# Attention sums made token-major in PSUM, stage ends moved behind the barrier, two layernorms in one stage

### What is the reference?

```python
x = L0_attn_x                                      # (4, 512, 128)
# for each layer; sa, ca, ga, sb, cb, gb are rows of silu(c) @ wmod
h = _layernorm(x, axis=-1) * (1 + ca) + sa
x = x + ga * attention(h)                          # ... head @ Wo (+ bo)
h = _layernorm(x, axis=-1) * (1 + cb) + sb
x = x + gb * mixture_of_experts(h)
# layer 1's attention begins with a layernorm of its own:
xn = (h - mu) / jnp.sqrt(var + 1e-05) * ln_g + ln_b
```

### What was edited?

Before, the attention's output product was made feature-major, summed into x and turned again by the layernorm. Now the output weights are multiplied by the gate ahead of time, x is turned into PSUM (token-major) while the attention still runs, and the output product is added to it there, token-major; the layernorm takes its statistics from that bank. The feature-major x is made by further products beside the layernorm and copied back on ScalarE. The copies of the joined heads stand behind the barrier, in the layernorm's stage. In layer 0 the selection of each core's own tokens (early or late) is spread over two gated weights and a reversed copy of the joined heads. Between the two layers, the gated sum of the experts, the modulated layernorm and the attention's own layernorm are one stage; the modulation is applied token-major, with rows that a product of ones and diagonals spreads over the partitions in the experts' stage. The split of the experts' input moves from the layernorm's ScalarE and GpSimd to ScalarE and VectorE at the start of the experts' stage. ScalarE's table loads for the next stage move too (square root to the last period of each attention, exponential into the relative attention). One PSUM tensor serves all stages. The diff, cut to its core:

```diff
...
+class Spread:
...
+    def diagonals(self, pool):
+        for i, column in enumerate(self.columns):
+            pool.tensor_scalar(self.diagonal[:, i, :], self.k["ident"], column, None, ALU.mult).then_inc(self.made, 1)
+    def rows(self, pe, bank):
+        n = len(self.columns)
+        pe.wait_ge(self.made, n)
+        pe.matmul(bank[:, 0:n * P], self.k["ones"], self.diagonal[:].rearrange("p i c -> p (i c)"), start=True, stop=True).then_inc(self.multiplied, 1)
+    def keep(self, act, bank):
+        n = len(self.columns)
+        act.wait_ge(self.multiplied, 1)
+        act.copy(self.values[:].rearrange("p i c -> p (i c)"), bank[:, 0:n * P]).then_inc(self.kept, 1)
...
-            for t in range(NT):
-                if tile_ready is not None:
-                    tile_ready(pe, t)
-                pe.transpose(tok[:, t, 0:P], src[:, t * P:(t + 1) * P], k["ident"]).then_inc(turned.sem, 1)
+            if handover is not None:
+                handover.tokens(pe, tok, turned.sem)
+            else:
+                for t in range(NT):
+                    if tile_ready is not None:
+                        tile_ready(pe, t)
+                    pe.transpose(tok[t], src[:, t * P:(t + 1) * P], k["ident"]).then_inc(turned.sem, 1)
             between("tensor", pe)
+            if handover is not None:
+                handover.features(pe, 0)
             keep_clock(pe, k, unread, idle_products[1])
             for c in range(2):
                 for t in tiles(c):
                     norm_ready.wait(pe, t + 1)
-                    tr = pe.transpose(back[:, c, (t - c * PC) * P:(t - c * PC + 1) * P], norm[:, t, :], k["ident"])
+                    tr = pe.transpose(back[c][:, (t - c * PC) * P:(t - c * PC + 1) * P], norm[:, t, :], k["ident"])
                 tr.then_inc(back_ready.sem, 1)
+                if handover is not None:
...
             act.activation(idle[:, 0:1], k["eps"], ACT.Sqrt)
             for c in range(2):
                 var_ready.wait(act, (c + 1) * PC)
...
+                handover.keep(act)
         @block.vector
         def _(ve):
             begin("vector", ve)
+            if handover is not None:
...
+                    ve.bn_stats(stats[:, t, :], tok[t]).then_inc(counted.sem, 1)
                 for t in tiles(c):
                     counted.wait(ve, t + 1)
...
+def add_double_layernorm(nc, shared, ps, add_experts, xP, dst, ntok, rows, mul, add, k, first, prepared, idle_products):
...
+        @block.tensor
+        def _(pe):
+            for t in range(NT):
+                pe.wait_ge(x_ready, t // 2 + 1)
+                pe.transpose(tok[t], xP[:, t * P:(t + 1) * P], k["ident"]).then_inc(turned.sem, 1)
+            keep_clock(pe, k, unread, idle_products[0])
+            for t in range(NT):
+                pe.wait_ge(modulated_ready, t + 1)
+                keep_clock(pe, k, unread, idle_products[1])
+            for c in range(2):
+                for t in tiles(c):
+                    norm_ready.wait(pe, t + 1)
+                    tr = pe.transpose(back[c][:, (t - 2 * c) * P:(t - 2 * c + 1) * P], norm[:, t, :], k["ident"])
+                tr.then_inc(back_ready.sem, 1)
+                keep_clock(pe, k, unread, idle_products[2 + c])
+        @block.scalar
+        def _(act):
+            act.activation(idle[:], k["eps"], ACT.Sqrt)
+            for n in range(2):
+                for c in range(2):
+                    act.wait_ge(var_ready, n * NT + 2 * (c + 1))
+                    act.activation(std[:, n, 2 * c:2 * c + 2], moments[:, n, 2 * c:2 * c + 2, 1], ACT.Sqrt, bias=k["eps"]).then_inc(std_ready, 1)
+            for c in range(2):
+                back_ready.wait(act, c + 1)
+                act.activation(dst[:, tokens(c)], back[c], ACT.Identity, bias=add, scale=mul)
+        @block.vector
+        def _(ve):
+            def count(n, source, c):
+                for t in tiles(c):
+                    if n == 0:
+                        turned.wait(ve, t + 1)
+                    else:
+                        ve.wait_ge(modulated_ready, t + 1)
+                    ve.bn_stats(stats[:, n, t, :], source(t)).then_inc(counted, 1)
+                for t in tiles(c):
+                    ve.wait_ge(counted, n * NT + t + 1)
+                    ve.bn_aggr(moments[:, n, t, :], stats[:, n, t, :]).then_inc(var_ready, 1)
+            def invert(n, c):
+                ve.wait_ge(std_ready, 2 * n + c + 1)
+                ve.reciprocal(rstd[:, n, 2 * c:2 * c + 2], std[:, n, 2 * c:2 * c + 2]).then_inc(inverted, 1)
+            add_experts(ve, x_ready)
+            for c in range(2):
+                count(0, lambda t: tok[t], c)
+            for c in range(2):
+                for t in tiles(c):
+                    ve.wait_ge(var_ready, t + 1)
+                    ve.scalar_tensor_tensor(out=centred[:, t, :], in0=tok[t], scalar=moments[:, 0, t, 0:1], in1=gain,
+                                            op0=ALU.subtract, op1=ALU.mult).then_inc(centred_ready, 1)
+                invert(0, c)
+                for t in tiles(c):
+                    ve.wait_ge(centred_ready, t + 1)
+                    ve.wait_ge(inverted, c + 1)
+                    ve.scalar_tensor_tensor(out=modulated[:, t, :], in0=centred[:, t, :], scalar=rstd[:, 0, t:t + 1], in1=shift,
+                                            op0=ALU.mult, op1=ALU.add).then_inc(modulated_ready, 1)
+                count(1, lambda t: modulated[:, t, :], c)
+            for c in range(2):
+                invert(1, c)
+                ve.wait_ge(inverted, 2 + c + 1)
+                for t in tiles(c):
+                    ve.wait_ge(var_ready, NT + t + 1)
+                    ve.tensor_scalar(norm[:, t, :], modulated[:, t, :], moments[:, 1, t, 0:1], rstd[:, 1, t:t + 1],
+                                     ALU.subtract, ALU.mult).then_inc(norm_ready.sem, 1)
+        @block.gpsimd
+        def _(pool):
+            prepared.biases(pool)
+            first["gpsimd"](pool)
+            turned.wait(pool, NT)
+            prepared.add_bias(pool)
+    for s, count in ((turned, NT), (norm_ready, NT), (back_ready, 2)):
+        s.leave(count)
...
@@ -377,12 +532,16 @@
                     for i in range(lo, hi):
                         tr = pe.transpose(JOINED[half][:, (i - lo) * P:(i - lo + 1) * P], o_norm[:, i, :], k["ident"])
                     tr.then_inc(o_joined, 1)
-                    keep_clock(pe, k, ps[:, 2, :], 3)
-            def project_out():
-                for half, (lo, hi) in enumerate(HALVES):
-                    pe.wait_ge(joined_copied, half + 1)
-                    pe.matmul(OUT[half], wo, o_sb[:, lo * P:hi * P], start=True, stop=True, skip_group_check=True).then_inc(wo_done, 1)
+                    keep_clock(pe, k, ps[:, 7, :], 2)
+            def spread_gates():
+                pe.wait_ge(gates_spread, 2)
+                pe.matmul(TURNED[:, 0:2 * P], k["ones"], gate_diag[:].rearrange("p i c -> p (i c)"), start=True, stop=True).then_inc(rows_done, 1)
+            def turn_x():
+                selection.wait_for(pe)
+                for t in range(NB):
+                    pe.matmul(TOK[t], xP[:, t * P:(t + 1) * P], k["ident"], start=True, stop=False, skip_group_check=True)
             def idle_products(p, count):
...
+            def spread_gates():
+                for i, flag in enumerate(("early", "late")):
+                    ve.tensor_scalar(gate_diag[:, i, :], k["ident"], gate, k[flag], ALU.mult, ALU.mult).then_inc(gates_spread, 1)
+            def scale_weights():
+                ve.wait_ge(rows_done, 1)
...
+        def copy_joined(act):
+            for half, (lo, hi) in enumerate(HALVES):
+                act.wait_ge(o_joined, half + 1)
+                act.copy(o_sb[:, lo * P:hi * P], JOINED[half]).then_inc(joined_copied, 1)
+        def reverse(ve):
+            ve.wait_ge(joined_copied, 2)
+            ve.tensor_copy(o_rev[:], o_sb[:, :TQ - 1:-1]).then_inc(reversed_copied, 1)
+        def tokens(pe, tok, done):
+            tile = lambda t: slice(t * P, (t + 1) * P)
+            early, late = output.gated[:, 0, :], output.gated[:, 1, :]
+            add = lambda t, rows, weights, last: pe.matmul(tok[t], rows, weights, start=False, stop=last, skip_group_check=True)
+            for t in range(NB):
+                pe.wait_ge(joined_copied, t // NQ + 1)
+                add(t, o_sb[:, tile(t)], early, False)
+            pe.wait_ge(reversed_copied, 1)
+            for t in range(NQ):
+                add(t, o_rev[:, tile(t)], late, True).then_inc(done, 1)
+            for t in range(NQ, NB):
+                add(t, o_sb[:, tile(t - NQ)], late, True).then_inc(done, 1)
+        def features(pe, step):
+            early, late = output.gated[:, 0, :], output.gated[:, 1, :]
+            add = lambda out, weights, rows, first=False: pe.matmul(out, weights, rows, start=first, stop=False, skip_group_check=True)
+            if step == 0:
```

(109 more changed lines are left out.)

256 lines of the change are left out of this document (142 added, 114 removed).

### What did one profiled run look like?

How to read it: one execution, slowest core, us unless ns; L and a number is a source line. 1 busy time by engine, 2 the same in 40 slices (tenths; PEclk the granted TensorE clock), 3 DMA queues, 4 the chain that set the end, 5 groups by cost and what they waited for, 6 DMA issues and landing times. The chain is left out here.

```text
span 284.6 us, 4980 instructions; the slowest of 8 cores (282.1 to 284.6 us)
## 1 busy us (share of the span) xinstructions
PE 259.7 (91%) x1745; PEld 195.8 (69%) x1745; DVE 173.3 (61%) x416; ACT 147.1 (52%) x276; POOL 128.6 (45%) x186
## 2 busy tenths in 40 slices
PE   1698889899999799999998999999999999799996
PEld 1544655556557578778566677789989776599884
DVE  1429473647105499999855696779768552380653
ACT  4530454536554474355625656765656563578900
POOL 9633979588911269910060277549857200100000
PEclk9999999999999889999999999999999999999999
DMA  6484221420200034000010800000000000000000
GB/s 124 148 203 142 74 76 40 149 75 2 83 2 0 12 138 143 24 0 3 0 37 0 316 1 2 1 0 2 0 3 1 2 2 0 0 2 0 2 1 18
DMA packets 6056, 13.03 MB, mean 46 GB/s; under 512 B 1808, under 2 KB 3472, under 8 KB 5904
## 3 DMA queue, kind: packets, MB, share of 16 engines
q1 hardware_dynamic: 6032, 12.72, 15.0%
HBM read 12.59 MB, written 0.13 MB: 45 GB/s over the span
## 5 line engine op out<-in xcount | busy, mean ns | idle before, releaser
L454 ACT ACTIVATE cau_pT<-cau_ps 128x512 f32<-128x512 f32 (+1 forms) x48 | 24.3, 529 | 29.5 <-PE cau_ps L353 29.2
L517 DVE TENSOR_REDUCE cau_negmax<-cau_ps 128x2 f32<-128x256 f32 (+3 forms) x32 | 25.7, 822 | 14.0 <-PE cau_ps L331 13.8
L987 DVE CUSTOM_DVE_ANT_0 rel_ps<-rel_ps,rel_diag 128x512 f32<-128x512 f32 x32 | 22.3, 700 | 15.4 <-PE rel_ps L695 14.0
L887 ACT ACTIVATE rel_probs<-rel_ps,rel_negmax 128x512 f32<-128x512 f32 x32 | 21.9, 689 | 13.2 <-DVE rel_negmax L987 12.7
L1241 PE MATMUL m_ps<-h_hi,up_hi 128*128 128x512 f32 (+1 forms) x70 | 25.0, 357 | 0.0
L892 ACT COPY rel_pT<-rel_ps 128x512 f32<-128x512 f32 x31 | 18.1, 583 | 11.8 <-PE rel_ps L776 11.8
L1243 PE MATMUL m_ps<-h_hi,up_lo 128*128 128x512 f32 (+1 forms) x70 | 24.1, 345 | 0.0
L1242 PE MATMUL m_ps<-h_lo,up_hi 128*128 128x512 f32 (+1 forms) x70 | 24.0, 343 | 0.0
L1598 POOL TENSOR_TENSOR up_lo<-raw,up_hi 128x512 fp32r<-128x512 f32 (+1 forms) x18 | 22.9, 1273 | 1.4
L776 PE MATMUL rel_ps<-const,rel_probs 128*128 128x128 f32 x128 | 19.2, 274 | 0.1
L1310 ACT CAST m_hid_hi<-m_hidden 128x512 fp32r<-128x512 f32 x17 | 10.6, 622 | 15.6 <-DVE m_hidden L1348 11.2
(11 more groups left out here) (298 smaller groups left out, 677.1 us busy)
## 6 DMA issues: line engine op xcount, KB each, us to landing
raw<-in_up SPq DMA_DIRECT2D x8, 512.0 KB, 4.1
down<-in_down SPq DMA_DIRECT2D x1, 2176.0 KB, 9.8
wqk<-in_wqk SPq DMA_DIRECT2D x2, 512.0 KB, 5.8
raw<-in_down SPq DMA_DIRECT2D x2, 512.0 KB, 3.4
wmod<-in_wmod SPq DMA_DIRECT2D x2, 384.0 KB, 5.9
const_own<-in_own SPq DMA_DIRECT2D x1, 522.0 KB, 4.9
raw<-in_pe SPq DMA_DIRECT2D x1, 512.0 KB, 3.3
raw<-in_wp SPq DMA_DIRECT2D x1, 512.0 KB, 3.7
```

Source lines behind the costliest of these rows:

```text
L454: act.activation(pT[:, (g * HG + h) % NPT, kind * T:kind * T + w], exp_bank(n)[:, 0:w], ACT.Exp).then_inc(exp_ready, 1)
L517: ve.tensor_reduce(negmax[:, i, col:col + QW + 1:QW], ps[:, first:first + 2, 0:(i + 1) * P], AX_X, ALU.max, negate=True).then_inc(max_read ...
L887: act.activation(probs[:, n % 2, i, :], S(i), ACT.Exp, bias=negmax[:, n, i:i + 1], scale=-1.0).then_inc(exp_ready, 1)
L987: ve.tensor_tensor_reduce(S(i), S(i), diag_of(n, i), -1.0, -NEG, ALU.add, ALU.min, negmax[:, n, i:i + 1]).then_inc(max_ready, 1)
```

### How fast was the old version?

| what | value |
|---|---|
| time, median of 3 runs | 290.72 us (288.59 to 305.2) |
| the profiled execution's own time | 286.35 us |
| span of its slowest core | 284.6 us (282.1 to 284.6 over the cores) |
| busy: TensorE, VectorE, ScalarE, GpSimd | 91%, 61%, 52%, 45% |
| TensorE's granted clock, median of each die | 0.997 and 1.000 |

### What was expected?

TensorE bounds the kernel inside its stages, chains of short steps at three stage changes. Gains of 1.2, 0.9 and 2.5 us, together 4.6 us off near 289 us, were given as 284.6 us, range 281.0 to 288.5 us.

### Faster or slower?

The kernel now needs 3.5% less time.

The changed kernel takes 278.43 us (277.9 to 279.33, 4 runs) against 289.65 us before: the ratio is 0.9645, with a 95% interval of 0.9595 to 0.9695. The profiled execution took 279.33 us, with 277.5 us as the span of its slowest core (275.2 to 277.5 us over the cores).

A forecast was written before the change was run, and what follows sets the result against it.

The forecast's parts named there:

- the end of the first stage change: Causal attention to gated experts: products that rebuild x give back some 0.8 us of the 2 us from earlier first statistics.
- the charge for the product that spreads the columns: Experts' stage before relative attention: a product that spreads three columns enters and costs about 0.75 us.
- The first stage change: Causal attention's joined heads to the first router product, 9.9 us before: first statistics 2 us earlier, net gain 1.2 us.
- The second: Experts' last product to relative attention's first projection, 12.8 us before: barrier, transposes, copies leave, modulating operations enter; net gain 0.9 us.
- Making one stage of two: Experts to relative attention: one barrier, four transposes, two copies leave, eight modulating operations enter; worth about 1.65 us.
- the eight modulating operations: Experts to relative attention: eight VectorE operations enter at about 0.36 us each (two take 0.73 us).
- The third: Relative attention's first join transpose to last experts' router, 8.15 us before: output product, sum, idle products, split leave or move; 2.5 us.
- The strongest way to the other side: New joint stage: TensorE waits more, its clock falls, products after two or three changes cost 2 us each, ending at 291 us.
- the router's 1.33 us: First router's time before the change, cited as an example of products running slow at a lower granted clock.

### Why was the prediction wrong?

The forecast had the direction and the main mechanism, short chains at three stage changes, but a gain of 4.6 us where 10.2 us were measured (288.59 to 278.43 us). 278.43 us lies below its range of 281.0 to 288.5 us, and "faster by over 2%", which came, had a chance of 0.40 against 0.55 for "within 2%". A slip in its sum (289 less 4.6 is 284.4 us, not 284.6 us) plays no part. Three terms failed: the end of the first stage change, the charge for the product that spreads the columns, and small edits at the second change that stood in no term.

**The main cause of the measured outcome** is that the three stage changes became shorter by 2.50, 2.73 and 2.73 us, 7.96 us together, and that the stages around them passed this on: the stretches between the stage changes moved by 0.2 us or less, but for 0.4 us that the first attention and its end lost. With the 0.2 us that the last stage gained, that is 7.7 us from the first score product on. Put back alone, the split of the experts' inputs cost 1.92 us in the two stretches (280.2 us, 2.0 us above the changed kernel with only its copies moved, on the same chip), and the two separate layernorm stages 1.72 us in their stretch. The earlier statistics at the two attention ends, 2.07 us and 1.28 us in the traces, come with the token-major sums; they and the small edits (1.03 us) were read from the traces and not undone alone.

**The first stage change (causal attention to gated experts), forecast at 1.2 us: mis-sized.** The first statistics were to start 2 us earlier, and did (2.07 us). The step that failed is the end of that stage: the products that rebuild x were to give back 0.8 us there, and the sum left out that the split of the experts' inputs leaves the same place. The rebuilding does set the end of that stage now: ScalarE's copy of the rebuilt x ends at 95.66 us, 1.34 us behind VectorE's last write of the layernorm's result (94.32 us). But the split on ScalarE, VectorE and GpSimd, which ended the stage before, took longer still: put back there, it made the stretch 0.46 us longer. So the end of the stage gave 0.45 us more instead of 0.8 us less, and the stretch measured 2.50 us.

**The second (gated experts to relative attention), forecast at 0.9 us: mis-sized in two terms.** Making one stage of two was taken as 1.65 us and measured 1.72 us. That total was right, though a part of it was off: the eight modulating operations took 2.38 us where 0.36 us each make 2.9 us. The product that spreads the columns was charged with its full 0.75 us; it took 0.81 us, yet the experts' stage grew by 0.07 us. TensorE has hardly a gap there, but VectorE sets the pace: between 130 and 135 us it was busy 4.72 to 4.82 of 5 us on the eight cores, and it waited 0.48 us at most for TensorE behind that product. Issued three times, the product made VectorE wait 0.78 to 1.91 us and that stage 0.78 us longer (medians; the kernel took 280.55 us), so the room is for about one. The kernel without the product was not run, and the 0.07 us also hold the split that moved into that stage. And 1.03 us came from small edits that the sum left out: without the twelve unread products behind the experts' last product, and with that product in halves, 0.61 us; with the bias sums on GpSimd instead of ahead of VectorE's statistics, 0.42 us (both read from the traces, not undone alone).

**The third (relative attention to squared experts), forecast at 2.5 us: right** (2.73 us). The split out of the way of the router is 1.46 us of it, the earlier statistics 1.28 us.

**The strongest way to the other side did not come.** A granted clock that falls because TensorE waits more was feared for the changed kernel; it was the kernel before that had it. On core 2 of its profiled execution TensorE was granted 0.50 (1.2 GHz, the lower of its two levels) for some 6 us behind the layernorm ahead of the gated experts, after a stretch in which it was busy 1.30 of 3 us; the slowest core, core 3, was granted 0.81 and then 0.62 there. With sixteen more unread products at that place the kernel before kept its clock on all cores (0.998 or more) and took 285.92 instead of 287.24 us, a ratio of 0.9965 (0.9952 to 0.9979). The Trainium skill says in "TensorE: Matmul & The Clock Gate", section "What's actually happening", that the low clock is the default and that activity releases the higher one; the granted clock on core 2, 1.00 with these products and 0.50 without them, agrees. In the changed kernel at most three cores of eight show a trace of it (a mean of 0.994), and with the split put back into the layernorms all eight did in every run (0.985 to 0.994). So the change did not only avoid this cost, it took most of it away, about 1.0 us; the prediction, which took the router's 1.33 us before the change as an example of slow products, did not count that as a gain.

**What moving the copies behind the barrier brought: nothing.** With both copies ahead of the barrier again the kernel took 278.17 us, and the two stretches were 0.12 us longer and 0.25 us shorter. The prediction counted nothing for it, rightly.

**What stays open.** The shorter stretches (7.7 us) and the clock (about 1.0 us) make 8.7 us. Against the kernel before on the later chip, at 287.24 us, the kernel with only the copies put back was 9.1 us faster (8.7 us by the ratio, 7.8 to 9.5 us). But the two profiled executions differ by 7.1 us only, in the spans of their slowest cores: up to the first score product the changed kernel took 19.25 us and the kernel before 18.56 us (medians of the cores). That start varies by 2 us between the cores of one execution, and it was 18.28 us in the changed kernel with the two layernorms in separate stages, so that a cost of the change at that place is not shown. In the first comparison the kernel before took 288.59 us, 1.35 us more than later, while the changed kernel's times agree with later ones; why the kernel before took longer there was not found.

### What carries over to other kernels?

Sum up a stage change link by link along the one chain that reaches the next stage's first product, and ask of each link that leaves what else stood behind it: a chain of three engines that splits or converts a result cost 1.46 us more ahead of the barrier than beside the next stage's first products. Look also for small work that stands at the wrong place, unread products or bias sums that reach past the link they stand beside, and compare stretches between landmarks over all cores: those of the stage changes repeat here to 0.1 us, where the times vary by 1 us or more. Charge a term of TensorE's time in full only where TensorE and not the engine beside it sets the pace.

### What did the hardware show that was not expected?

VectorE's normalising of two 128 x 128 tiles took 0.73 us where it reads PSUM (L204 before, L245 with two stages) and 0.60 us where it reads SBUF (L350 after), 65 ns less for each. The Trainium skill gives in "Perfetto Trace Analysis", section "Optimizing Scalar/DVE Operations", an overhead of about 60 ns for each such instruction on SBUF and 125 ns on PSUM; the difference agrees. It does not show in the operations with two tensor inputs beside it: two tiles took 0.58 us with the first input in PSUM (L336 after) and 0.61 us with both inputs in SBUF (L342 after).

The granted clock fell on core 2 of the kernel before although TensorE's longest wait there was 1.78 us, for the router, behind eight unread products; core 0 of the same execution had the same wait and kept 1.00.
